# Ternary weights: a stage of their own, or pieces worked off during the mix

## The edit

The stage `ternary` is gone. The host hands over the three matrices transposed, and the mix reads them in pieces of 128 x 1024 (24 pieces, each loaded twice) through a ring of five places in `S["x"]`. In each unit of the mix ScalarE adds up the absolute values of one or two pieces (units 0 to 19), and from unit 9 on writes one ternary piece to bf16 after GpSimd has rounded (for the third matrix ScalarE rounds) and clipped it. The partition sums go through a small tensor in memory and come back on all partitions. The keys are loaded tile by tile into four places; some tiles of the mix lie in `S["x"]`, `S["list"]` and `S["logits"]`, and the ternary weights' tiles are allocated before `mix`. New semaphores' declarations are left out below.

```diff
--- before.py
+++ after.py
...
             nc.gpsimd.memset(S["round"][:], ROUND)
+            nc.gpsimd.memset(S["minus_round"][:], -ROUND)
             nc.gpsimd.memset(S["two"][:], 2.0)
...
-def ternary(nc, A, S):
+def mix(nc, A, S):
...
+        KEYS = 4
+        RING = 5
+        PIECE = 1024
+        PIECES = INNER * C // P // PIECE
+        pieces = [S["x"][:].rearrange("p a c -> p (a c)")[:, k * PIECE:(k + 1) * PIECE] for k in range(RING)]
+        absum = sb("abs_sums", [P, 3, PIECES], F32)
+        part = sb("abs_part", [P, 3], F32)
+        parts = sb("abs_parts_row", [P, P], F32)
+        total_abs = sb("abs_total", [P, 3], F32)
+        rscale = sb("weight_rscale", [P, 3], F32)
+        kt = sb("key", [P, KEYS, T], F32)
         km = sb("key_min", [P, T], F32)
...
+        spare = RING * PIECE // C
+        dmax, guess, rden = (S["x"][:, spare + 2 * k:spare + 2 * k + 2, :] for k in range(3))
+        rem = S["list"][:].bitcast(F32)
+        corr = S["logits"][:].rearrange("p i e -> p (i e)")
         ps_ua = ps("ps_bonus_arg", [P, T], F32)
...
         def key(c):
-            return kt[:, c // CT % 2, c % CT, :]
+            return kt[:, c % KEYS, :]
...
         def key_here(eng, c):
-
-            if c == 0:
-                eng.wait_ge(key_first, 16)
-            elif c == 1:
-                eng.wait_ge(key_in[0], 16)
-            elif c % CT == 0:
-                eng.wait_ge(key_in[c // CT], 16)
+            eng.wait_ge(key_in[c % KEYS], 16 * (c // KEYS + 1))
+
+        SUMS, TERNARY = range(2)
+
+        def weight_work(u):
+
+            if u < 4:
+                return [(SUMS, 0, 2 * u), (SUMS, 0, 2 * u + 1)]
+            work = []
+            if 4 <= u < 20:
+                work.append((SUMS, 1 + (u - 4) // PIECES, (u - 4) % PIECES))
+            if u >= 9:
+                work.append((TERNARY, (u - 9) // PIECES, (u - 9) % PIECES))
+            return work
+
+        order = [w for u in range(N + 1) for w in weight_work(u)]
+        place = {w: n for n, w in enumerate(order)}
+        SUMMED, SCALED = (5, 13, 21), (7, 15, 23)
+
+        def weight(m, j):
+            if m < 2:
+                return S["wT"][m][:, j // 2, j % 2 * PIECE:(j % 2 + 1) * PIECE]
+            return S["wT"][m][:, 2 * j:2 * j + 2, :]
+
+        def piece(n):
+            return pieces[n % RING]
+
+        def shaped(ap, m):
+            return ap if m < 2 else ap.rearrange("p (k c) -> p k c", c=C)
+
+        def piece_here(eng, n):
+            eng.wait_ge(piece_in[n % RING], 16 * (n // RING + 1))
...
         def _(sp):
...
+            def load_key(c):
+                if c >= KEYS:
+                    sp.wait_ge(expuv, 2 * (c - KEYS) + 2)
+                sp.dma_start(kt[:, c % KEYS, :], A["side_T"][c // CT, c % CT * P:(c % CT + 1) * P, :]).then_inc(key_in[c % KEYS], 16)
+
+            def load_piece(n):
+                _, m, j = order[n]
+                if n >= RING:
+                    sp.wait_ge(piece_used, n - RING + 1)
+                if m < 2:
+                    src = A[("gate_T", "up_T")[m]][j // 2 * P:(j // 2 + 1) * P, j % 2 * PIECE:(j % 2 + 1) * PIECE]
+                else:
+                    src = A["down_T"][2 * j * P:(2 * j + 2) * P, :].rearrange("(k p) c -> p k c", p=P)
+                sp.dma_start(shaped(piece(n), m), src).then_inc(piece_in[n % RING], 16)
+
+            def share_sums(m):
+                sp.wait_ge(part_done, m + 1)
+                sp.dma_start(S["abs_parts"][m:m + 1, :].rearrange("a p -> p a"), part[:, m:m + 1]).then_inc(part_out, 16)
+                sp.wait_ge(part_out, 16 * (m + 1))
+                if m:
+                    sp.wait_ge(total_done, m)
+                sp.dma_start(parts[:], S["abs_parts"][m:m + 1, :].to_broadcast([P, P])).then_inc(parts_in, 16)
+
+            for c in range(3):
+                load_key(c)
+            n = 0
+            for u in range(N + 1):
+                if u % 2 == 0 and u // 2 + 3 < CHUNKS:
+                    load_key(u // 2 + 3)
+                while n < len(order) and n <= max([place[w] for w in weight_work(min(u + 3, N))] + [-1]):
+                    load_piece(n)
+                    n += 1
+                if u == 1:
+                    sp.dma_start(S["ln"][:], A["L0_ffn_ln_weight"].rearrange("(a i) -> a i", a=1).to_broadcast([P, INNER])).then_inc(ln_in, 16)
+                if u in SUMMED:
+                    share_sums(SUMMED.index(u))
+            for c in range(CHUNKS - KEYS, CHUNKS):
+                key_here(sp, c)
+            sp.wait_ge(ln_in, 16)
+            sp.wait_ge(piece_used, len(order))
...
                     act.wait_ge(refined, u)
-                nc.scalar.activation(corr[:], rem[:], ACT.Identity, scale=-1.0, bias=S["two"][:, 0:1]).then_inc(corrected, 1)
+                nc.scalar.activation(corr, rem, ACT.Identity, scale=-1.0, bias=S["two"][:, 0:1]).then_inc(corrected, 1)
+
+            def sums(m, j):
+                n = place[SUMS, m, j]
+                piece_here(act, n)
+                nc.scalar.activation(weight(m, j), shaped(piece(n), m), ACT.Abs, accum_out=absum[:, m, j:j + 1]).then_inc(piece_used, 1)
+
+            def weight_round(m, j):
+                n = place[TERNARY, m, j]
+                piece_here(act, n)
+                act.wait_ge(scale_done, m + 1)
+                nc.scalar.activation(piece(n), piece(n), ACT.Identity, scale=rscale[:, m:m + 1], bias=S["round"][:, 0:1]).then_inc(act_rounded, 1)
+
+            def ternary(m, j):
+                act.wait_ge(clipped, m * PIECES + j + 1)
+                nc.scalar.activation(weight(m, j), shaped(piece(place[TERNARY, m, j]), m), ACT.Identity,
+                                     bias=S["minus_round"][:, 0:1]).then_inc(piece_used, 1)
+
+            def weights(u):
+                if u + 1 <= N:
+                    for kind, m, j in weight_work(u + 1):
+                        if kind == TERNARY and m == 2:
+                            weight_round(m, j)
+                for kind, m, j in weight_work(u):
+                    if kind == SUMS:
+                        sums(m, j)
+                    else:
+                        ternary(m, j)
...
                     guess_of(u - 2)
+                weights(u)
             correct(N - 3)
...
             correct(N - 1)
+            weights(N)
...
                     pool.wait_ge(corrected, u)
-                nc.gpsimd.tensor_tensor(rem[:], dmax[:, u % 2, :], guess[:, u % 2, :], ALU.mult).then_inc(timed, 1)
+                nc.gpsimd.tensor_tensor(rem, dmax[:, u % 2, :], guess[:, u % 2, :], ALU.mult).then_inc(timed, 1)
...
                     pool.wait_ge(ratio, u - 1)
-                nc.gpsimd.tensor_tensor(rden[:, u % 2, :], corr[:], guess[:, u % 2, :], ALU.mult).then_inc(refined, 1)
+                nc.gpsimd.tensor_tensor(rden[:, u % 2, :], corr, guess[:, u % 2, :], ALU.mult).then_inc(refined, 1)
+
+            def weight_clip(m, j):
+                v = piece(place[TERNARY, m, j])
+                if m < 2:
+                    piece_here(pool, place[TERNARY, m, j])
+                    pool.wait_ge(scale_done, m + 1)
+                    nc.gpsimd.tensor_scalar(v, v, rscale[:, m:m + 1], ROUND, ALU.mult, ALU.add).then_inc(pool_rounded, 1)
+                    pool.wait_ge(pool_rounded, m * PIECES + j + 1)
+                else:
+                    pool.wait_ge(act_rounded, j + 1)
+                nc.gpsimd.tensor_scalar(v, v, ROUND + 1.0, ROUND - 1.0, ALU.min, ALU.max).then_inc(clipped, 1)
...
                     times_guess(u - 2)
+                for kind, m, j in weight_work(u + 1):
+                    if kind == TERNARY:
+                        weight_clip(m, j)
             refine(N - 3)
...
                                         ps_num[u % 4][:].rearrange("p (n c) -> p n c", n=TT), ALU.mult).then_inc(ratio, 1)
+
+            def abs_part(m):
+                dve.wait_ge(piece_used, place[SUMS, m, PIECES - 1] + 1)
+                nc.vector.tensor_reduce(part[:, m:m + 1], absum[:, m, :], AX.X, ALU.add).then_inc(part_done, 1)
+
+            def weight_scale(m):
+                dve.wait_ge(parts_in, 16 * (m + 1))
+                nc.vector.tensor_reduce(total_abs[:, m:m + 1], parts[:], AX.X, ALU.add).then_inc(total_done, 1)
+                dve.wait_ge(total_done, m + 1)
+                nc.vector.tensor_scalar(S["wscale"][:, m:m + 1], total_abs[:, m:m + 1], 1.0 / (INNER * C), EPS,
+                                        ALU.mult, ALU.max).then_inc(scale_seq, 1)
+                dve.wait_ge(scale_seq, m + 1)
+                nc.vector.reciprocal(rscale[:, m:m + 1], S["wscale"][:, m:m + 1]).then_inc(scale_done, 1)
...
                     bonus_arg(u + 2)
+                if u in SUMMED:
+                    abs_part(SUMMED.index(u))
+                if u in SCALED:
+                    weight_scale(SCALED.index(u))
             for u in range(N - 4, N):
...
         S["lists"] = nc.dram_tensor("lists", [P * 512, 1], U32, kind="Internal").ap()
```

(58 more changed lines are left out.)

## What the kernel has to compute

```python
def weight_quant(w):
    s = 1.0 / jnp.clip(jnp.mean(jnp.abs(w)), EPS, None)
    return jnp.clip(jnp.round(w * s), -1.0, 1.0) / s

# mix, per batch b and channel, for layers 0 and 1
ek, ekv = exp(min(k, 30)), exp(min(k, 30)) * v        # k = v = side input
nf, df = forward scan of ekv, ek: a = a * decay + ekv_t
nb, db = the same, reversed
ratio = (nf + nb - ekv + euk * v) / max(df + db - ek + euk, 1e-8)

# layer 0 feed-forward
h = silu(bit_linear(x, w_gate)) * bit_linear(x, w_up)
out = bit_linear(rms_norm(h, ln_weight), w_down)
```

## Where the time went without the edit

| what | value |
|---|---|
| median of 3 runs | 1370.57 us (1370.53 to 1371.84) |
| profiled execution, its own time | 1371.37 us |
| its span in the profile | 1369.7 us |
| mean granted TensorE clock | 0.864 |
| PE busy | 1028.3 us, 75% |
| DVE (VectorE) busy | 853.7 us, 62% |
| ACT (ScalarE) busy | 674.5 us, 49% |
| POOL (GpSimd) busy | 507.1 us, 37% |
| HBM read | 110.70 MB |

### Profiler output for the unedited kernel

The page is one execution under the profiler, slowest core; times in us unless marked ns, Lnnn a source line. Parts: engine busy times, 40 slices in busy tenths (PEclk is TensorE's granted clock), DMA queues, the critical chain, the costliest instruction groups (busy, mean ns, idle before and its releaser), DMA issues. The chain is left out here.

```text
span 1369.7 us, 27656 instructions
## 1 busy us (share of the span) xinstructions
PE 1028.3 (75%) x6293; PEld 823.2 (60%) x6294; DVE 853.7 (62%) x1729; ACT 674.5 (49%) x1229; POOL 507.1 (37%) x521
## 2 busy tenths in 40 slices
PE   5999892358888886760599998989998999988000
PEld 5988882323434444550588886878887787776000
DVE  6999993758888875664534635353645555451754
ACT  3766667737877773220534635354645545452000
POOL 3776672114444442765121211112211112110776
PEclk9999996569999996555699999999999999989555
DMA  2004004330000001111744526254554555433676
GB/s 64 32 6 149 2 1 154 123 123 1 1 0 0 0 1 39 47 47 57 218 134 135 191 94 203 79 188 134 173 164 151 183 163 179 148 126 111 187 229 205
DMA packets 104277, 145.21 MB, mean 106 GB/s; under 512 B 12096, under 2 KB 61248, under 8 KB 103584
## 3 DMA queue, kind: packets, MB, share of 16 engines
q1 hardware_dynamic: 79056, 85.55, 19.1%
q0 software_dynamic: 13648, 38.06, 9.7%
q10 hardware_dynamic: 11520, 20.98, 4.1%
HBM read 110.70 MB, written 33.85 MB: 106 GB/s over the span
## 5 line engine op out<-in xcount | busy, mean ns | idle before, releaser
L1416 POOL COPY e_index<-s_list 128x1 uint32 x81 | 26.4, 325 | 416.1 <-PE ps_rows_T L1440 409.0
L1561 DVE TENSOR_TENSOR e_rows_T_low<-ps_rows_T,e_rows_T_high 128x512 fp32r<-128x512 f32 x81 | 55.7, 688 | 142.2 <-ACT e_rows_T_high L1511 141.7
L803 POOL TENSOR_TENSOR hidden_ln<-hidden,s_ln 128x512 f32<-128x512 f32 x64 | 90.1, 1409 | 143.0 <-DVE hidden L851 143.0
L1534 ACT ACTIVATE e_out<-ps_e_out 128x512 f32<-128x512 f32 x80 | 47.5, 593 | 153.7 <-PE ps_e_out L1449 153.7
L1556 DVE TENSOR_TENSOR e_gate_up_low<-e_stage_gate_up,e_gate_up_high (+1 forms) x64 | 61.1, 954 | 96.5 <-ACT e_gate_up_high L1505 96.5
L1419 POOL DMA_INDIRECT e_rows<-rows,e_index x81 | 86.9, 1073 | 71.3 <-POOL e_index L1416 71.3
L1447 PE MATMUL ps_e_gate<-e_gate_up_high,e_rows_T_high 128*128 x320 | 111.0, 347 | 0.0
L1447 PE MATMUL ps_e_out<-e_down_high,e_hidden_T_high 128*128 (+1 forms) x240 | 104.5, 435 | 6.9 <-DVE e_hidden_T_low L1569 4.4
L1448 PE MATMUL ps_e_gate<-e_gate_up_low,e_rows_T_high 128*128 x320 | 103.7, 324 | 0.0
L1449 PE MATMUL ps_e_gate<-e_gate_up_high,e_rows_T_low 128*128 x320 | 103.5, 324 | 0.0
L1447 PE MATMUL ps_e_up<-e_gate_up_high,e_rows_T_high 128*128 x320 | 100.8, 315 | 0.0
(11 more groups left out here) (234 smaller groups left out, 3168.1 us busy)
## 6 DMA issues: line engine op xcount, KB each, us to landing
results<-e_out ACTq DMA_DIRECT2D x80, 256.0 KB, 2.0
e_stage_gate_up<-in_L_ffn_Wg SPq DMA_DIRECT2D x32, 384.0 KB, 4.7
e_stage_gate_up<-in_L_ffn_Wu SPq DMA_DIRECT2D x32, 384.0 KB, 5.5
e_stage_down<-in_L_ffn_Wd SPq DMA_DIRECT2D x32, 256.0 KB, 3.0
s_x<-in_L_ffn_w_gate SPq DMA_DIRECT2D x1, 4096.0 KB, 16.9
weight_stage<-in_L_ffn_w_up SPq DMA_DIRECT2D x1, 4096.0 KB, 13.6
s_x<-in_L_ffn_w_down SPq DMA_DIRECT2D x1, 4096.0 KB, 13.9
rows<-r_mixed SPq DMA_DIRECT2D x16, 256.0 KB, 2.0
```

What stands on the lines that cost most here:

```text
L803: nc.gpsimd.tensor_tensor(hp[:, par, n * 512:(n + 1) * 512], h[:, n % 2, :], S["ln"][:, n * 512:(n + 1) * 512], ALU.mult).then_inc(hp_done, 1)
L1561: nc.vector.tensor_tensor(xl[:, par, :], ps_x[:], xh[:, par, :].bitcast(F32), ALU.subtract).then_inc(xl_done, 1)
```

## Expected

VectorE was taken to bound the mix before, at 6.1 us a unit, with ScalarE and GpSimd just above that after the change. 1370.6 - 65.8 + 16 = 1320.8 us; predicted 1321 us, range 1308 to 1333.

## Timing with the edit

New time over old: 0.9638, so faster.

| what | before | after |
|---|---|---|
| median, us | 1370.55 (1370.19 to 1371.84, 4 runs) | 1320.99 (1318.45 to 1322.45, 4 runs) |
| profiled execution, own time / span, us | 1371.37 / 1369.7 | 1318.45 / 1316.7 |
| granted TensorE clock | 0.864 | 0.875 |
| DVE / ACT / POOL busy, us | 853.7 / 674.5 / 507.1 | 813.0 / 689.3 / 542.0 |
| HBM read, MB | 110.70 | 123.48 |

The ratio of after to before is 0.9638, with a 95% interval of 0.9622 to 0.9653: 49.6 us less. In the traces the load of `x` comes 52.3 us earlier and the span is 53.0 us shorter, so that nearly all of it lies before that load. The profiled execution of the changed kernel was 2.5 us faster than its median and that of the kernel before 0.8 us slower than its own, which is why the traces differ by more than the medians.

A forecast was written before the change was run, and what follows sets the result against it.

The forecast's parts named there:

- The gap: Between the mix's last ratio and the load of `x`: the ternary stage's 65.8 us, no engine full, would vanish.
- The cost to the mix: In the mix, which takes over the weight work: added costs were estimated to sum to 16 us.
- Sixteen crowded units: Mix units 8 to 23: ScalarE and GpSimd just above VectorE's 6.1 us; 6.8 us a unit, 11 us in all.
- A memory round trip for the second total: Mix unit 15: VectorE waits for a total SyncE issues only after a piece wait of unit 14; 2 us.
- Last eight units: Mix units 24 to 31: ScalarE about 6.25 us a unit, GpSimd 5.4; 1 us added in all.
- Two sums a unit at the start: Start of the mix: two absolute sums a unit come in on ScalarE; 2 us added.
- The other side: In the mix ScalarE, GpSimd and VectorE run in turn, not side by side: 1424 us; chance of slower 0.02.

## Looking back

### Why the prediction was right, and where its sum was wrong

**The outcome.** A stage of 65.8 us was taken out and the mix, which took its work over, became 13.2 us longer (its last ratio done at 233.5 us instead of 220.3). The trace shows 52.3 us less to the next load of `x`, the runs 49.6 us. That is the main cause: ScalarE and GpSimd had room beside VectorE, 40.8 and 43.6 us busy of 60 before. With the weights transposed and the stage kept the kernel gained 10.5 us (1360.72 us); the other four fifths come from moving the work into the mix. The mechanism of the prediction was this one, and it was right.

**The gap.** The prediction took 65.8 us off, from last ratio to load of `x`. The load now follows 0.3 us after the mix, so 65.5 us went.

**The cost to the mix.** Predicted as 16 us, measured as 13.2. The total held by luck as much as by reasoning, because its terms erred in opposite ways, the first by 11 us one way, the second by 7 us and the missing end by 4 us the other:

- *Sixteen crowded units (8 to 23), at 6.8 us each where 6.1 were taken for before, 11 us in all.* GpSimd does need that pace: with VectorE's wait out of the way it ran without a gap at 6.76 us a unit. But in the changed kernel it does not show: without the wait these units took 99.0 us, before 99.6 (6.2 each, not 6.1). GpSimd's products, up to 3.7 us ahead of VectorE's scans before, fell to 1.5 us behind them by unit 14; then VectorE stood 9.2 us, GpSimd worked on, and in unit 18 its product was only 0.1 us behind, where without that wait it was 3.9 us behind. The step that failed is to turn the busy time of a second engine into time of the mix without asking what else makes VectorE stand. Part of the result is luck of another kind: VectorE's minimums over the key happened to take 3.3 us less in these units, which hid some 2.8 us of cost.
- *A memory round trip for the second total, 2 us.* It was 9.2 us of waiting, the largest term. The prediction names the late issue behind the wait for a piece and gives no duration for the transfers: the sums lay ready for 9.0 us before they were sent, the store of 128 elements of 4 bytes needed 8.0 us to land, the row back 4.3 us.
- The two are not to be added. With the round trip sent over ScalarE's queue the wait vanished and the kernel took 1316.67 us, 3.8 us earlier in the trace instead of 9.2, as units 16 to 23 grew to 54.6 us. With GpSimd's clip cut to 64 of 1024 columns besides they fell to 50.1 us; with the clip cut and the wait kept they took 49.9, 1.8 us of them a new wait for the third total. So in the changed kernel the wait is what is paid, and most of GpSimd's need is hidden in it.
- *Last eight units, 1 us.* Units 24 to 30 cost 43.2 us against 43.1, but at the end of the mix the time from the last unit's first scan to the last ratio grew from 17.3 to 21.3 us. What ScalarE and GpSimd are behind is harmless while VectorE has other units to scan, and is paid where it has none. GpSimd's last product (the refined reciprocal) began 20.0 us after the last unit's first scan, before 16.0. With the second total's round trip issued earlier and the load of `x` at 234.1 us, cutting ScalarE's rounding brought that load 2.8 us forward, 1.5 us of it in this end; cutting GpSimd's clip in the changed kernel brought 2.3 us and made the end 2.5 us shorter. The prediction had no term for the end.
- *Two sums a unit at the start, 2 us.* It was nothing: units 0 to 3, which have the two sums, took 21.2 us before and after. Units 0 to 15 less the wait took 95.4 us against 94.5, of which about 1 us is VectorE's work on the first total, with a wait of 0.3 us. Cutting all the sums to 64 columns, with the round trip issued earlier, did not move the load of `x` at 234.1 us.

**The other side.** The prediction gave a small chance to the engines running in turn instead of side by side (1424 us). That did not occur: from 120 to 168 us VectorE was busy 47.1 of 48 us, with ScalarE busy 36.2 and GpSimd 41.8 us beside it.

What stays open: how the 4 us at the end divide between ScalarE and GpSimd, as each was cut alone, both helped, and they were not cut together.

### What to carry to other kernels

These are lessons of one kernel. Work moved beside a bound engine was first paid out of the lead that the bound engine had, and showed only when the lead was used up or when the stage ended; count the end as a term of its own. Where the bound engine stands for a while, an engine that has its inputs catches up, so a wait and a second engine's overload are not simply added: here the wait of 9.2 us was paid, and taking it away uncovered the other and gave only 3.8 us. A total over partitions that goes through memory costs two transfers in series, and the program holds its queue between them; issued earlier in the same queue it gained nothing (1319.16 against 1320.99 us), as the loads behind it came late.

### What the runs showed of the hardware

The smallest transfer was among the slow ones: the store of 128 elements of 4 bytes, one from each partition, took 6.8, 7.0 and 8.0 us to land in the changed kernel, and 10.0 to 10.6 us from ScalarE's queue in three experiments; pieces of 512 KB took medians of 3.7 to 6.2 us in the changed kernel from 100 to 120 us. The loads ahead of it do not explain that: the piece issued 0.4 us before the store of 8.0 us landed in 3.7 us, and the store of 6.8 us was issued with no load under way. Loads of 512 elements of 4 bytes at the kernel's start took 2.2 to 2.4 us, and a store of 256 KB later on 2.0 us. The Trainium skill, page "DMA: Bandwidth & Descriptors", section "Specifications", says that transfers under 512 bytes are not at line rate, as they are read, changed and written back; the stores agree in direction, the small loads of 2.2 us do not show it, and no run here tells how much of the 8 us is due to that.

VectorE's minimum over the key (128 x 512) took 0.39 us at best, a median of 1.35 us in the kernel before and 0.76 us after, although GpSimd had more to do; all sixteen together took 16.1 us before and 12.2 after. The timelines of VectorE and GpSimd in the kernel before:

```profile
136.04 1.35 DVE L536 TENSOR_SCALAR key_min<-key 128x512 f32<-128x512 f32 x1
```

```profile
135.84 1.27 POOL L506 TENSOR_TENSOR den_reciprocal<-guess_correction,den_reciprocal_guess 128x512 f32<-128x512 f32 x1 [0.83 <-ACT guess_correction L462]
```

The instruction begins 0.2 us into GpSimd's and ends 0.28 us after it. So it is throughout: the 24 minimums of both kernels that began while an instruction of GpSimd's was under way (0.1 us or more into it) all ended 0.27 to 0.33 us after it, and the other eight took 0.39 to 0.43 us. The Trainium skill, page "SBUF — State Buffer", section "SBUF: two separate sides", tells of a port pair that these two engines share and that one of them holds for a whole instruction while the other fully blocks, for some kinds of VectorE's instructions. The rows agree, and what counted here is where the two met, not how much GpSimd had to do. The 3.9 us that this gave back over the mix, 3.3 of them in units 8 to 23, pay for part of the new work; that share was read from the rows and not tested alone.
